# Attention outputs of all heads in one transposed bank, with row sums from the exponentials

### What is the reference?

```python
# layer 0: x (64, 128, 256), adj (64, 128, 128)
nx = _ln(x, ln1_g, ln1_b)
q = (nx @ wq + bq).reshape(b, s, H, HD).transpose(0, 2, 1, 3)
k = (nx @ wk + bk).reshape(b, s, H, HD).transpose(0, 2, 1, 3)
v = (nx @ wv + bv).reshape(b, s, H, HD).transpose(0, 2, 1, 3)
scores = jnp.einsum('bhqd,bhkd->bhqk', q, k) / np.sqrt(HD) + bias
attn = jax.nn.softmax(scores, axis=-1)
out = jnp.einsum('bhqk,bhkd->bhqd', attn, v)
out = out.transpose(0, 2, 1, 3).reshape(b, s, d)
x1 = residual + (out @ wo + bo)
n2 = _ln(x1, ln2_g, ln2_b)
x = x1 + jax.nn.gelu(n2 @ w1 + b1, approximate=False) @ w2 + b2
# layer 1: two rounds of one-head attention with masks, a product and a layernorm each
# layer 2: eight heads as above, without bias values, then layernorm
# layer 3: one head of 256 features, then layernorm
```

### What was edited?

The exponentials give row sums by their accumulators (a column for each of the 16 blocks of head and graph); one reciprocal inverts them (R_inv), GpSimd copies each inverse over the 32 features of its head (R_wide), TensorE transposes that (R), and ScalarE copies it to SBUF (R_out). The values lose the column of ones. The output of all heads is made in one step and one bank (O), transposed: the values are the weights, 32 columns of them, in four column groups, one for each head of a half, and the probabilities the moving data, 128 columns, in five products of parts instead of two wide matmuls. It waits for all four items. VectorE multiplies the bank with the spread inverses (O_out), ScalarE adds the bias and rounds (T_hi), VectorE makes the low part (T_lo); the transposes of the outputs, T_full and T_rest fall away for these two places. The ring for the probabilities becomes twice as long. Costs and priorities of the order are new, so the whole order is another.

```diff
-P_RING = N_ITEMS
-CONSTS = 4
+P_RING = 2 * N_ITEMS
+CONSTS = 2
-FULL = ("0", "0a", "0m", 3, "3a")
+FULL = ("0", "0m", 3)
+TURNED = ("0a", "3a")
...
-    "PE": {"T": (436, 601), "k": (1434, 1599), "q": (1434, 1599), "v": (1434, 1599), "S": (1490, 1620), "P": (436, 601), "O": (298, 463),
+    "PE": {"T": (436, 601), "k": (1434, 1599), "q": (1434, 1599), "v": (1434, 1599), "S": (1490, 1620), "P": (436, 601), "O": (1230, 1395), "R": (436, 601),
            "o": (1434, 1599), "h": (1434, 1599), "y": (1434, 1599), "qk": (1434, 1599), "S1": (444, 609), "P1": (218, 383),
            "u": (1434, 1599), "A": (864, 1029), "w_mm": (1728, 1893)},
...
-            "exp": (1000, 1135), "P_hi": (478, 590), "gelu": (715, 830), "h_hi": (524, 630), "qk_out": (760, 840), "exp1": (700, 808),
+            "exp": (1400, 1520), "R_out": (478, 590), "P_hi": (478, 590), "gelu": (715, 830), "h_hi": (524, 630), "qk_out": (760, 840), "exp1": (700, 808),
...
-EARLIER = {'A': -49381, 'O': 7989,
...
+EARLIER = {'A': 822048, 'O': -48629,
...
     def split(s, l, *deps):
-        t = op("T", s, l, 0, *deps)
+        t = op("T", s, l, 0, *deps) if l not in TURNED else deps[0]
+        if l in TURNED:
+            return op("T_lo", s, l, 0, op("T_hi", s, l, 0, t))
         if l in FULL:
...
-        outs = []
+        exps, lows = [], []
         for j in range(N_ITEMS):
-            ago = lambda name, m: nth(name, -(-(m - j) // N_ITEMS), (j - m) % N_ITEMS) if m > j else (name, s, l, j - m)
             mask = op("mask", s, l, j, ("S", s, l, N_ITEMS - 1), ("bias", s, 0, 0) if l == 0 else ("edges", s, 0, 0))
-            PT = op("P", s, l, j, op("exp", s, l, j, mask), ago("P", 1), ago("O", P_RING))
-            lo = op("P_lo", s, l, j, op("P_hi", s, l, j, PT))
-            outs.append(op("O_out", s, l, j, op("O", s, l, j, lo, values, ago("O", 1)), nth("norm", 2, 0)))
-        t = split(s, f"{l}a", op("norm", s, l, 0, *outs))
+            exps.append(op("exp", s, l, j, mask, nth("R_inv", 2, 0)))
+            PT = op("P", s, l, j, exps[-1], ("P", s, l, j - 1) if j else nth("P", 1, N_ITEMS - 1), nth("O", 2, 0))
+            lows.append(op("P_lo", s, l, j, op("P_hi", s, l, j, PT)))
+        spread = op("R_out", s, l, 0, op("R", s, l, 0, op("R_wide", s, l, 0, op("R_inv", s, l, 0, *exps, nth("R_wide", 2, 0)), values)))
+        O = op("O", s, l, 0, *lows, values, nth("O", 1, 0))
+        t = split(s, f"{l}a", op("O_out", s, l, 0, O, spread), ("load_cols", 0, 0, 0))
         return op("o", s, l, 0, t, *ready[f"o{l}"])
 
     def one_head(s, l, x):
@@ -486,9 +492,9 @@
 
...
-        v = [sb(f"v{n}", [P, B, H, 1 + 3 * HD], BF16) for n in range(2)]
+        v = [sb(f"v{n}", [P, B, H, 3 * HD], BF16) for n in range(2)]
         kT = [sb(f"kT{n}", [P, 2, C, R], F32R) for n in range(2)]
-        rinv = [sb(f"rinv{n}", [P, B, H], F32) for n in range(2)]
+        total, rinv = ([sb(f"{name}{n}", [P, B, H], F32) for n in range(2)] for name in ("total", "rinv"))
         neg_max = [sb(f"neg_max{n}", [P, B, H], F32) for n in range(2)]
...
-        takers = {taker(u): n for u, n in bank_of.items() if u[0] not in ("S", "S1")}
+        takers = {taker(u): n for u, n in bank_of.items() if u[0] not in ("S", "S1", "O", "R")}
...
-                elif name == "norm":
-                    for j in range(N_ITEMS):
-                        pool.wait_ge(*emptied(("O", s, l, j)))
-                    heads = xn[s][:].rearrange("p b (h d) -> p (b h) d", d=HD)
-                    scale = rinv[turn(s, l)][:].rearrange("p b h -> p (b h)").unsqueeze(2).broadcast_to([P, B * H, HD])
-                    nc.gpsimd.tensor_tensor(heads, heads, scale, ALU.mult).then_inc(heads_ready.sem, 1)
+                elif name == "R_wide":
+                    pool.wait_ge(*rinv_ready.at(("R_inv", s, l, 0)))
+                    pool.wait_ge(*v_ready.at(("v_low", s, l, 0)))
+                    each = rinv[turn(s, l)][:].rearrange("p b h -> p (b h)").unsqueeze(2).broadcast_to([P, B * H, HD])
+                    nc.gpsimd.tensor_copy(xn[s][:].rearrange("p b (h d) -> p (b h) d", d=HD), each).then_inc(wide_ready.sem, 1)
...
                 elif name == "T":
-                    src = xn[s] if l in ("0", "0a", "0m", "3a") else x[s]
+                    src = xn[s] if l in ("0", "0m") else x[s]
                     if l in ("0", "0m"):
                         pe.wait_ge(*xn_ready.at(("apply", s, "0" if l == "0" else "mid", 0)))
-                    elif l in ("0a", "3a"):
...
+                elif name == "R":
+                    pe.wait_ge(*wide_ready.at(("R_wide", s, l, 0)))
+                    enter(op)
+                    for g in range(B * C):
+                        b, c = g // C, g % C
+                        last = nc.tensor.transpose(halves(op)[:, c, b * P:(b + 1) * P], xn[s][:, b, c * P:(c + 1) * P], ident[:, :])
                 elif name == "O":
-                    if i == 0:
-                        pe.wait_ge(*v_ready.at(("v_low", s, l, 0)))
-                        pe.wait_ge(made.sem, CONSTS)
-                    took(("P", s, l, i))
-                    enter(op)
-                    p = p16[:, item(s, l, i) % P_RING]
-                    wide = 1 + 3 * HD
-                    for g, b, n in blocks(i):
-
-
-                        values, at = v[turn(s, l)][:, b, n], g * P
-                        mm(flat(op)[:, at:at + wide], p[:, 0, g, :], values, start=True, stop=False, skip_group_check=True)
-                        last = mm(flat(op)[:, at:at + wide - HD], p[:, 1, g, :], values[:, 0:wide - HD], start=False, stop=True, skip_group_check=True)
+                    pe.wait_ge(*v_ready.at(("v_low", s, l, 0)))
+                    for j in range(N_ITEMS):
+                        took(("P", s, l, j))
+                    enter(op)
+                    for g in range(B * C):
+                        b, c = g // C, g % C
+                        for n, (part, a) in enumerate(((0, 2), (1, 1), (0, 1), (1, 0), (0, 0))):
+                            for h in range(HC):
+                                last = mm(halves(op)[h * HD:(h + 1) * HD, c, b * P:(b + 1) * P], v[turn(s, l)][:, b, c * HC + h, a * HD:(a + 1) * HD],
+                                          p16[:, item(s, l, h) % P_RING, part, g, :], start=n == 0, stop=n == 4)
                 elif name == "o":
...
                     u = ("T", s, l, 0)
-                    if l in FULL:
+                    if l in TURNED:
+                        if first_of["T_hi", l] == op:
+                            act.wait_ge(cols_in.sem, 16)
+                        act.wait_ge(*heads_ready.at(("O_out", s, int(l[0]), 0)))
+                        for c in range(C):
+                            last = activation(xT[s][:, 0, c], full(s)[:, c], ACT.Identity, bias=cols[SHIFT[l]][:, c:c + 1])
+                        last.then_inc(hi_taken.sem, 1)
...
-                        last = activation(e[:, item(s, l, i) % E_RING, g, :], by_block(u)[:, g], ACT.Exp, scale=-1.0, bias=neg_max[turn(s, l)][:, b, n:n + 1])
+                        last = activation(e[:, item(s, l, i) % E_RING, g, :], by_block(u)[:, g], ACT.Exp, scale=-1.0, bias=neg_max[turn(s, l)][:, b, n:n + 1],
+                                          accum_out=total[turn(s, l)][:, b, n:n + 1])
...
+                elif name == "R_out":
+                    read(("R", s, l, 0))
+                    activation(full(s), halves(("R", s, l, 0)), ACT.Copy).then_inc(spread.sem, 1)
...
+                    if first_of[name, l] != op:
+
+                        dve.wait_ge(bias_ready.sem, bias_ready.count[op] - 1)
...
                     dve.wait_ge(*hi_taken.at(("T_hi", s, l, 0)))
+                    if l in TURNED:
+                        for c in range(C):
+                            last = V.scalar_tensor_tensor(out=xT[s][:, 1, c], in0=full(s)[:, c], scalar=cols[SHIFT[l]][:, c:c + 1],
+                                                          in1=xT[s][:, 0, c].bitcast(F32), op0=ALU.add, op1=ALU.subtract)
+                        last.then_inc(turned_ready.sem, 1)
+                        continue
...
+                elif name == "R_inv":
+                    dve.wait_ge(*exp_ready.at(exps[s, l][-1]))
+                    n = turn(s, l)
+                    V.reciprocal(rinv[n][:, :, :], total[n][:, :, :]).then_inc(rinv_ready.sem, 1)
                 elif name == "O_out":
-
-                    u = ("O", s, l, i)
+                    u = ("O", s, l, 0)
                     filled_by(u)
-                    V.reciprocal(rinv[turn(s, l)][:].rearrange("p b (c h) -> p (b c) h", h=HC)[:, :, i], by_block(u)[:, :, 0])
-                    rows_ = xn[s][:].rearrange("p b (c h d) -> p (b c) h d", c=C, d=HD)[:, :, i]
-                    parts = by_block(u)[:, :, 1:1 + 3 * HD].rearrange("p g (a d) -> p g d a", d=HD)
-                    V.tensor_reduce(out=rows_, in_=parts, op=ALU.add, axis=AX.X).then_inc(taken[bank_of[u]].sem, 1)
+                    dve.wait_ge(*spread.at(("R_out", s, l, 0)))
```

(86 more changed lines are left out.)

### What does the profiler show before the change?

How to read it: one execution, slowest core, us unless ns; L and a number is a source line. 1 busy time by engine, 2 the same in 40 slices (tenths; PEclk the granted TensorE clock), 3 DMA queues, 4 the chain that set the end, 5 groups by cost and what they waited for, 6 DMA issues and landing times.

```text
span 260.8 us, 6260 instructions; the slowest of 8 cores (257.5 to 260.8 us)
## 1 busy us (share of the span) xinstructions
PE 232.2 (89%) x2248; PEld 220.7 (85%) x2248; DVE 202.9 (78%) x730; ACT 178.0 (68%) x451; POOL 139.8 (54%) x131
## 2 busy tenths in 40 slices
PE   6499598998899997999999899999999898996980
PEld 5499486997899997999999899998889797996870
DVE  2769979999996564191339359999999999897955
ACT  2446958989999594953796476788855889734430
POOL 3578338396758999681037303241166883566511
PEclk9859959999999999999999999999999999999997
DMA  7994005003110221210000000000000000001021
GB/s 152 255 259 144 1 3 153 11 19 85 26 38 3 89 72 44 84 40 3 0 0 3 0 4 0 4 0 3 0 4 3 0 4 0 4 0 40 3 80 40
DMA packets 10653, 10.89 MB, mean 42 GB/s; under 512 B 768, under 2 KB 10496, under 8 KB 10496
## 3 DMA queue, kind: packets, MB, share of 16 engines
q1 hardware_dynamic: 10624, 10.50, 14.5%
HBM read 9.45 MB, written 1.05 MB: 40 GB/s over the span
## 4 chain that ended last, share of the span: by engine, by line
DVE 44%; PE 35%; ACT 8%; issue 6%; DMA 2%; POOL 2%; SPq 1%; POOLq 0%; DVEq 0%; ACTq 0%
PE bank L710 8%; PE bank L712 8%; PE bank L711 8%; DVE bank L1026 7%; DVE stats L1059 4%; DVE xn L1071 4%; ACT e L960 4%; DVE p L1022 3%; PE bank L777 3%; DVE x L1131 3%; DVE x L1083 3%; DVE xn L1077 3%; DMA cols_all<-in_columns 2%; DVE neg_max L1026 2%; DVE xn L1118 2%
## 5 line engine op out<-in xcount | busy, mean ns | idle before, releaser
L1026 DVE CUSTOM_DVE_ANT_0 bank<-bank,bias 128x128 f32<-128x128 f32 x152 | 38.9, 322 | 6.5 <-PE bank L872 6.3
L960 ACT ACTIVATE e<-bank,neg_max 128x128 f32<-128x128 f32 x128 | 35.3, 415 | 6.4 <-DVE neg_max L1026 6.4
L691 POOL TENSOR_TENSOR xT<-xn,xT 128x512 fp32r<-128x512 f32 x20 | 26.1, 1310 | 18.7 <-ACT xT L925 15.6
L667 POOL TENSOR_TENSOR rstd<-var_eps,minus_half 128x2 f32<-128x2 f32 x24 | 18.9, 790 | 29.8 <-DVE var_eps L1065 29.3
L701 POOL TENSOR_TENSOR hT<-h,hT 128x512 fp32r<-128x512 f32 x16 | 20.6, 1300 | 18.7 <-ACT hT L981 18.7
L685 POOL TENSOR_TENSOR x<-x,rows_all 128x512 f32<-128x512 f32 x16 | 20.7, 1302 | 14.1 <-PE bank L777 11.4
L752 PE MATMUL bank<-ident 128*128 128x128 f32 x144 | 22.2, 306 | 4.9 <-DVE p L1022 2.3
L937 ACT ACTIVATE xn<-bank,cols_all 128x256 f32<-128x256 f32 x32 | 15.2, 549 | 14.9 <-PE bank L777 11.6
L752 PEld LDWEIGHTS bank<-ident 128*128 128x128 f32 x144 | 20.3, 219 | 5.3 <-DVE p L1022 2.6
L710 PE MATMUL bank<-xT,w_w 128*128 128x256 f32 x80 | 24.0, 299 | 0.0
L810 PE MATMUL bank<-ident,e 128*128 128x128 f32 x128 | 20.1, 281 | 3.8 <-ACT e L960 3.7
(11 more groups left out here) (122 smaller groups left out, 871.7 us busy)
## 6 DMA issues: line engine op xcount, KB each, us to landing
stage<-in_L_gnn_w SPq DMA_DIRECT2D x8, 256.0 KB, 4.9
rows_all<-in_rows SPq DMA_DIRECT2D x1, 1536.0 KB, 11.5
x<-in_x SPq DMA_DIRECT2D x4, 256.0 KB, 6.1
out<-x SPq DMA_DIRECT2D x4, 256.0 KB, 2.2
adj<-in_adj SPq DMA_DIRECT2D x4, 128.0 KB, 7.4
stage<-in_L_gnn_WcT SPq DMA_DIRECT2D x2, 256.0 KB, 2.9
stage<-in_L_gnn_Wo SPq DMA_DIRECT2D x2, 256.0 KB, 3.0
stage<-in_L_gnn_wq SPq DMA_DIRECT2D x1, 256.0 KB, 4.1
```

The lines of the kernel that those rows point to most:

```text
L691: nc.gpsimd.tensor_tensor(xT[s][:, 1], full(s), xT[s][:, 0].bitcast(F32), ALU.subtract).then_inc(rest_ready.sem, 1)
L960: last = activation(e[:, item(s, l, i) % E_RING, g, :], by_block(u)[:, g], ACT.Exp, scale=-1.0, bias=neg_max[turn(s, l)][:, b, n:n + 1])
L1026: return V.tensor_tensor_reduce(out=scores, in0=scores, in1=mask, op0=ALU.add, op1=ALU.min, scale=-scale, scalar=GREATEST, accum_out=neg)
```

### How long did it take before?

| what | value |
|---|---|
| time, median of 3 | 260.68 us (260.18 to 260.74) |
| profiled execution, its own time | 262.64 us |
| span of its slowest core | 260.8 us |
| TensorE busy | 232.2 us (89%) |
| VectorE busy | 202.9 us (78%) |
| ScalarE busy | 178.0 us (68%) |
| GpSimd busy | 139.8 us (54%) |
| chain that ended last, by engine | VectorE 44%, TensorE 35%, ScalarE 8%, issue 6% |
| L1150, reciprocal of 128x2 | 158 ns |
| L1125, 128x512 from a bank on VectorE | 685 ns |
| L1095, 128x256 from a bank on VectorE | 474 ns; the chain shows a pair in 0.78 us |
| L697, product with the inverses on GpSimd | 8 times, 1053 ns |
| L691, subtraction on GpSimd, 128x512 | 20 times, 1310 ns |

### Did it help?

The kernel now needs 1.9% more time.

The changed kernel took 266.5 us in the median of 4 runs (265.19 to 278.12), against 260.71 us (260.18 to 260.74) for the kernel before. The ratio is 1.019, with a 95% interval of 1.0147 to 1.0233: 1.9% slower, clear of the noise, and outside the range that was given. (The execution of 278.12 us was a disturbed one and is in the median, not in the ratio.) The profiled execution took 267.36 us; its cores' spans go from 259.3 to 265.6 us, where those of before went from 257.5 to 260.8.

The account below looks back on a forecast made before the run. VectorE was taken to set the pace through most of both eight-head stretches, ScalarE at 58 to 84 us. 5 us gained in the second half, 2 lost in the first, 0 at the end: 257.3 us, range 251 to 264.

Parts of the forecast that it names:

- VectorE loses 9 us, and 5 of them show in the second half: VectorE drops sums (16.8 us) and reciprocals (5.6), gains 13 us of new steps: net 9 less, some 5 in the second half.
- ScalarE's sums cost 12 us of ScalarE, 2 us of time: Row sums add 0.09 us to each of 128 exponentials, 12 us more on ScalarE; about 2 us between 58 and 84 us.
- The column groups overlap: On TensorE, an attention's eighty 128-column matmuls in four column groups take about the 1.1 to 1.2 us of the old sixteen pairs.
- The rival of no overlap: Eighty matmuls take 4.7 instead of 1.2 us; TensorE grows some 20 us, to 280 us; slower in all 0.31.
- VectorE is the limit in the second half: VectorE, busy 25.83 of 26 us at 162 to 188 us, sets the pace there, so the exchange pays.
- the gain of 3 to 4 us: Whole kernel: 5 us gained in the second half, 2 lost in the first, 0 at the end.
- The prediction's term for the end of the chain: Behind the last head: about 2 us shorter without the transpose, longer by 1.5 us of exponentials and waiting for four items; 0.

### Why was the prediction wrong?

**Main cause.** The change gave VectorE a step that reads two operands from SBUF, the low part of the outputs, and in the third layer GpSimd's products of 1.3 us run beside it. VectorE's step then lasts until GpSimd's has ended: in one case two of them took 2.52 us instead of 0.88, and TensorE sat idle for 2.41 us waiting for them. Taking one operand from the PSUM bank there, with order and banks as in a control, brought the kernel from 266.96 to 263.15 us, 3.8 us, and the kernel before stood at 261.62. The old form had this subtraction on GpSimd itself. The program has a list, SHARED, of steps of VectorE and GpSimd that it never lays out beside each other; GpSimd's products are on it, the new low part is not. An order with it on the list was not tried.

**VectorE loses 9 us, and 5 of them show in the second half: wrong.** This is the term of the sum that was mis-sized. For each attention the prediction took 0.8 us for the two 256-wide steps, from the low parts of the keys, which read a bank. Measured: 1.68 us a pair in the mean (838 ns each), and three of the four pairs of the third layer took 1.9 to 2.5 us from start to end. VectorE's busy time fell by 2.8 us. The length counts, as TensorE waits for it before the product with Wo. The Trainium skill, page "SBUF — State Buffer", section "SBUF: two separate sides", says that VectorE, in an operation with two SBUF inputs, and a GpSimd operation that reads SBUF take one shared pair of ports in turn, and that the one that comes second waits for the whole instruction of the other. By that rule the low parts had to be costed with GpSimd's neighbours, and the traces agree for VectorE: 1.5 us beside a product of 1.3 us, 0.48 us alone, and 0.48 us beside one when an operand came from the bank. No run shows GpSimd waiting.

**ScalarE's sums cost 12 us of ScalarE, 2 us of time: near in size, wrong in effect.** An exponential with its sum took 0.35 us from start to start against 0.27, and ScalarE was busy 9.6 us less without the sums. But without them the changed kernel took 266.83 us, no less than its 266.5; and with the sums alone added the kernel before took 270.65 instead of 261.52 us. The 2 us were read from ScalarE's full windows in the old order (25.97 of 26 us at 58 to 84 us), and the change brings a new order, laid out for the longer exponentials. It is not that ScalarE had room there: on six of eight cores it is still busy 24.9 to 25.2 of those 26 us. Other waits ended as late as its own.

**The column groups overlap: right.** Eighty matmuls took 1.30 us, where sixteen pairs of wider ones, at 0.07 us a pair, make 1.1 to 1.2. The rival of no overlap, with 280 us, fell.

**VectorE is the limit in the second half: right in place, but the gain was never realised.** VectorE was full at 162 to 188 us before (25.83 of 26 us) and nearly is after (25.60). Of the 22.4 us that it gave up in sums and reciprocals, 20.3 came back as new steps, where 13 were forecast, and 5.8 of these are stall in the low parts of the outputs. Stalls as such are not new: VectorE's steps together lie 16 to 18 us above the medians of their kinds in the old kernel, and 19 in the new one if the low parts are held against 474 ns. A replay, with each engine's order kept and the costs of the program's own table, weighs them. By the table alone the new order ends 4.9 us before the old one. With VectorE's measured excess put in, the old order gets some 8 us longer and the new one 13 to 14, and the low parts of the outputs are 4.9 us of that. This is an estimate; the kernels with and without the stalls of the third layer bore it out there (3.8 us).

**What stays open.** The kernel took 9.2 us more than the 257.3 forecast, and the stalls of the third layer are 3.8 of them. Without them it is still 0.6% (0.2 to 1.1%) above the kernel before, and the gain of 3 to 4 us that the prediction expected did not come. Two things stand in the traces. In the first eight-head stretch, 20 to 60 us, TensorE is busy 31.1 to 32.5 of 40 us over the eight cores, against 34.5 to 35.4 before, so the new order lets it wait some 3 us more there. The slowest core of each, before and after, in busy us (instructions) of TensorE, its weight loads, VectorE, ScalarE and GpSimd, then the granted clock:

```profile
20.00:60.00 40.00, 35.10 (x412) 32.71 (x411) 37.82 (x152) 31.66 (x87) 25.31 (x21) 0.91 0.19 56
```

```profile
20.00:60.00 40.00, 31.07 (x389) 29.07 (x386) 33.69 (x132) 31.65 (x118) 20.59 (x19) 0.90 0.21 59
```

And the time is that of the slowest core: between 20 and 240 us TensorE's granted clock was at its lower level, 1.2 of 2.4 GHz, for 0 to 7 us on a core of the kernel before and for 7 to 17 us on one of the changed kernel. With the stalls of the third layer gone, cores with a mean clock of 0.986 or more took 255.0 us in the mean, against 257.9 us for such cores of the kernel before: there the forecast gain of 3 us does show. But cores below 0.972 took 259.8, and the kernel before had no such core in the runs beside them. Whether the clock makes these cores late, or the waits of TensorE that stand before its fall do, is not shown, as no run held the clock fixed or filled the waits. The stalls in layer 0 carry 1.6 us of VectorE, and were not removed alone. The prediction's term for the end of the chain, put at nothing, was not measured apart.

### What carries over to other kernels?

When a step moves from GpSimd or from a bank to VectorE with two SBUF operands, cost it with what GpSimd does beside it: 0.48 us became 1.5 us here, and one operand from PSUM made it 0.48 us again. An edit that removes a stall but keeps a bank or buffer longer measures both; a control with the same order and numbers separates them (no gain in one run, where TensorE waited 3 us for the bank, and 3.8 us in the other). In a kernel whose whole order is laid out anew, the busy share of the old windows doesn't price a step, and an edit within a fixed order tells only whether the step is critical in that order: 128 row sums added to the old order cost 9 us, and taken out of the new one they gained nothing.

### What did the runs show of the hardware?

- VectorE's step of 128x256 with two SBUF operands took 470 to 482 ns alone. Started while a GpSimd product or difference of two SBUF tensors ran, it ended 0.28 to 0.29 us after that one, on all eight cores: it took 1.48 to 1.51 us where GpSimd's had just begun and 0.73 to 1.12 us where it was under way. A step already running when GpSimd's began kept its length. GpSimd's products of 128x512 beside it took 1.26 to 1.35 us. With one operand from a bank the low parts of the outputs took 468 to 487 ns, with GpSimd beside them or not.
- Reading the accumulator of a 128x128 exponential adds 0.08 to 0.09 us from start to start, though the read alone shows 0.2 us.
- Matmuls with 32 weight columns in four column groups and 128 moving columns run at 16 ns each; the eighty that fell into a stretch at the lower clock took 2.03 us instead of 1.30.
- After TensorE's wait of 2.41 us for the low part its granted clock was at the lower level (1.2 of 2.4 GHz) for 3.4 us from 229.2 us on; 256-column matmuls then started 0.21 us apart instead of 0.12. Four of eight cores showed such a stretch from 225 to 229 us on, three in the control (the changed kernel with other bank numbers), and none once the stalls there were gone; the other four had a wait as long (2.40 to 2.41 us) and stayed at the upper level.
